# An edge network of a graph network: 32 short scans per stage become one long scan with a carry column

**Profile.** One profiled execution on the slowest core, in us unless ns is written; L12 is line 12 of the kernel. 1 busy time (PEld: TensorE's weight loads), 2 busy tenths in 40 slices (PEclk: granted clock), 3 DMA queues, 4 the chain that ended last, 5 costly groups with the idle time before them and its releaser, 6 DMA issues. The chain is left out here.

```text
span 13421.1 us, 105408 instructions
## 1 busy us (share of the span) xinstructions
PE 4434.2 (33%) x23122; PEld 2435.7 (18%) x23122; DVE 7476.4 (56%) x21857; ACT 1767.2 (13%) x5045; POOL 7803.9 (58%) x7658
## 2 busy tenths in 40 slices
PE   3557720001333331000012888888850000000551
PEld 2445510001222221000011333323220000000131
DVE  7998820153555553199923989999861111111654
ACT  0002200000110110000001333333320000000140
POOL 1677776645777774545535555555535777777102
PEclk9999999999999999999999999999985555555785
DMA  7224421131222223023211111111110111110642
GB/s 308 58 54 111 111 46 27 46 122 47 63 67 65 63 67 127 22 118 131 120 61 30 33 32 32 33 32 33 30 21 21 25 25 27 26 25 26 243 197 108
DMA packets 785580, 951.54 MB, mean 71 GB/s; under 512 B 582446, under 2 KB 696294, under 8 KB 760072
## 3 DMA queue, kind: packets, MB, share of 16 engines
q1 hardware_dynamic: 502214, 375.12, 9.8%
q10 hardware_dynamic: 40224, 396.02, 7.5%
q0 software_dynamic: 242944, 178.62, 6.5%
HBM read 513.38 MB, written 447.75 MB: 72 GB/s over the span
## 5 line engine op out<-in xcount | busy, mean ns | idle before, releaser
L505 POOL DMA_INDIRECT net_g_st<-tab,net_g_ix x1568 | 1507.9, 962 | 1193.0 <-DMA net_g_ix<-src_pad 706.9
L505 POOL DMA_INDIRECT sort_g_st<-table_rows,sort_g_ix x1568 | 1479.9, 944 | 810.4 <-issue 505.6
L1079 POOL DMA_INDIRECT perm<-pm_buf,pm_ix x1568 | 1520.4, 970 | 526.3 <-issue 496.4
L1136 POOL DMA_INDIRECT perm<-pm_buf,pm_ix x1568 | 1519.2, 969 | 516.6 <-issue 495.5
L1450 DVE TENSOR_TENSOR net_pr<-net_pp,net_hk 128x512 f32<-128x512 f32 x2352 | 1462.5, 680 | 235.9 <-PE net_pp L1551 211.6
L1121 DVE TENSOR_TENSOR_SCAN pm_buf<-keep_d,pm_buf,pm_in 128x28 f32<-128x28 f32 x1792 | 328.7, 261 | 1636.1 <-DMA pm_ix<-pos_i 1635.8
L974 DVE TENSOR_TENSOR_SCAN ws_acc<-keep_s,ws_state,ws_acc 128x98 f32<-128x98 f32 x2112 | 973.1, 542 | 20.5 <-POOL ws_acc L960 15.2
L452 PE MATMUL pm_rk_look<-pm_rk_run_sb,pm_rk_oh_hi_t 98*128 98x128 f32 x1568 | 571.4, 488 | 1184.0 <-DVE pm_rk_before L409 1168.7
L1551 PE MATMUL net_pp<-net_fT,wall 32*128 32x512 f32 x4704 | 898.0, 673 | 130.3 <-DVE net_pr L1450 124.4
L958 POOL TENSOR_TENSOR ws_acc<-ws_in,l_vals 128x3136 f32<-128x3136 f32 x64 | 502.2, 7847 | 536.7 <-ACTq L992 432.5
L1560 PE MATMUL net_py<-net_pr,sel 128*32 128x512 f32 x4704 | 785.6, 627 | 1.5 <-DVE net_pr L1450 1.5
(11 more groups left out here) (410 smaller groups left out, 11818.6 us busy)
## 6 DMA issues: line engine op xcount, KB each, us to landing
rowsS<-ws_acc ACTq DMA_DIRECT2D x16, 6468.0 KB, 16.7
fill_d<-sort_zero ACTq DMA_DIRECT2D x17, 3136.0 KB
sort_rk_krow<-key_rows ACTq DMA_DIRECT2D x56, 896.0 KB
pm_rk_krow<-key_rows ACTq DMA_DIRECT2D x56, 896.0 KB
perm<-pm_buf,pm_ix POOLq DMA_INDIRECT x3136
fill_s<-sort_zero ACTq DMA_DIRECT2D x10, 3136.0 KB
unpack_in<-perm SPq DMA_DIRECT2D x8, 3626.0 KB
ws_in<-perm SPq DMA_DIRECT2D x16, 1813.0 KB
```

What stands on the lines that cost most here:

```text
L505: g.indirect_dma_start(S.st[k][:, j, :], None, S.table, bass.IndirectOffsetOnAxis(ap=S.ix[k][:, j:j + 1], axis=0)).then_inc(S.s_rows[k], 16)
L1079: g.indirect_dma_start(out, bass.IndirectOffsetOnAxis(ap=ix[k][:, j:j + 1], axis=0), buf[k][:, j, :], None).then_inc(s_put[k], 16)
L1136: g.indirect_dma_start(out, bass.IndirectOffsetOnAxis(ap=ix[k][:, j:j + 1], axis=0), buf[k][:, j, :], None).then_inc(s_put[k], 16)
```

**Old kernel.**

| | before |
|---|---|
| time, median of 3 runs (lowest to highest) | 13404.33 us (13399.64 to 13420.98) |
| the profiled execution's own time | 13422.66 us |
| its span | 13421.1 us, 105408 instructions |
| busy: DVE | 7476.4 us (56%) |
| busy: POOL | 7803.9 us (58%) |
| busy: PE | 4434.2 us (33%) |
| busy: ACT | 1767.2 us (13%) |
| edge network in the span | about 7212 to 9920 us |
| in 8100 to 9600 us: PE, DVE, ACT, POOL busy | 1236, 1360, 590, 843 us of 1500 |

**Task.**

```python
def _forward(x, edge_src, edge_dst, edge_vec, emb, norm, W1, W2):
    xs = concat([x[edge_src, :8], x[edge_dst, :8]], axis=1)
    xv = concat([x[edge_src, 8:].reshape(E, 8, 3), x[edge_dst, 8:].reshape(E, 8, 3)], axis=1)
    y1, y2 = _sph(edge_vec)
    h = 2.0 ** 0.5 * relu(emb @ W1 / 10.0 ** 0.5)
    w = (h @ W2 / 16.0 ** 0.5).reshape(E, 7, MUL, MOUT)
    ...  # s_out, g_out, v_out: products of xs, xv, y1, y2 with w, edge by edge
    s_act = TANH_GAIN * tanh(s_out)
    gates = TANH_GAIN * tanh(g_out)
    edge_ftr = concat([s_act, (gates[:, :, None] * v_out).reshape(E, 24)], axis=1) * norm[:, None]
    return segment_sum(edge_ftr, edge_dst, num_segments=N)
```

**Patch.** The rows of the destination nodes are copied by ACT into a feature-major tile `hx` of 32 x 29 elements per partition, the flags into a tile `keep_h` of the same shape, and column 0 of each feature holds the last value of the stage before, with a flag of 0. One scan over all 928 elements then does what 32 scans did. The results are written feature-major into `rx` by DVE, scanned in the same way with flags in `keep_r`, and copied back into edge order by ACT before they are stored. The slots of these operations in the turns of DVE and ACT move, and so does the order in which SP waits for stores and loads.

```diff
@@ -1322,6 +1322,9 @@
         hd = [ph.sb(f"hd{k}", [P, SG, D]) for k in range(2)]
         F = [ph.sb(f"F{k}", [P, SG, FW]) for k in range(2)]
         t3 = ph.sb("t3", [P, SG, 16, 3])
+        hx = [ph.sb(f"hx{k}", [P, D, SG + 1]) for k in range(2)]
+        rx = [ph.sb(f"rx{k}", [P, D, SG + 1]) for k in range(2)]
+        keep_h, keep_r = ph.sb("keep_h", [P, D, SG + 1]), ph.sb("keep_r", [P, D, SG + 1])
         fT = [ph.sb(f"fT{k}", [FW, BE]) for k in range(2)]
         hk = [ph.sb(f"hk{k}", [P, BE]) for k in range(2)]
         pr = [[ph.sb(f"pr{k}_{j}", [P, BE]) for j in range(6)] for k in range(2)]
@@ -1329,11 +1332,10 @@
         o = [ph.sb(f"o{k}", [P, SG, NOUT]) for k in range(2)]
         u3 = ph.sb("u3", [P, SG, MOUT, 3])
         res = [ph.sb(f"res{k}", [P, SG, D]) for k in range(2)]
-        last = ph.sb("last", [P, D])
         pp = [ph.ps(f"pp{k}", [P, BE]) for k in range(6)]
         px, py = ph.ps("px", [P, BE]), ph.ps("py", [P, BE])
-        names = ("in", "xs", "cp", "emb", "dt", "F", "Fused", "of", "res", "out", "free")
-        s_in, s_xs, s_cp, s_emb, s_dt, s_F, s_Fu, s_of, s_res, s_out, s_free = ([ph.sem(f"{x}{k}") for k in range(2)] for x in names)
+        names = ("in", "hx", "xs", "rk", "rx", "cp", "emb", "dt", "F", "Fused", "of", "res", "out", "free")
+        s_in, s_hx, s_xs, s_rk, s_rx, s_cp, s_emb, s_dt, s_F, s_Fu, s_of, s_res, s_out, s_free = ([ph.sem(f"{x}{k}") for k in range(2)] for x in names)
         (s_own, s_tr, s_fT, s_P, s_H, s_h, s_pr, s_S, s_oT, s_B, s_pb, s_tanh, s_z) = (
             ph.sem(x) for x in ("own", "tr", "fT", "P", "H", "h", "pr", "S", "oT", "B", "pb", "tanh", "z"))
         pairs = STAGES // 2
@@ -1370,7 +1372,7 @@
                                  K.emb.rearrange("(p c w) -> p c w", p=P, w=10)[:, bass.ds((i * 2 + k) * SG, SG), :]).then_inc(s_emb[k], 16)
 
                 def store(i, k):
-                    sp.wait_ge(s_res[k], i + 1)
+                    sp.wait_ge(s_res[k], i + 2)
                     sp.dma_start(out[0:EP, :].rearrange("(p c) w -> p (c w)", p=P)[:, bass.ds((i * 2 + k) * (SG * D), SG * D)],
                                  res[k][:].rearrange("p c w -> p (c w)")).then_inc(s_out[k], 16)
                     sp.wait_ge(s_out[k], 16 * i + 16)
@@ -1381,15 +1383,15 @@
 
                     if left > 1:
                         load_rows(i + 1, 1)
+                    if left > 1:
+                        load_emb(i + 1, 0)
                     if not first:
                         store(i - 1, 1)
-                    if left > 1:
-                        load_emb(i + 1, 0)
                     if left > 2:
                         load_rows(i + 2, 0)
-                    store(i, 0)
                     if left > 1:
                         load_emb(i + 1, 1)
+                    store(i, 0)
 
                 sp.wait_ge(s_z, 1)
                 for k in range(2):
@@ -1409,23 +1411,25 @@
                 for k in range(2):
                     st.did(v.memset(F[k][:], 0.0))
                     v.sem_inc(s_of[k], 1)
-                st.step(v.tensor_copy(last[:], init))
+                for x in (keep_h, keep_r):
+                    st.did(v.memset(x[:, :, 0], 0.0))
+                st.did(v.memset(rx[1][:, :, SG], 0.0))
+                st.step(v.tensor_copy(hx[1][:, :, SG], init))
                 v.sem_inc(s_z, 1)
                 v.sem_inc(s_pr, 6)
-                st.step(v.memset(res[1][:, SG - 1, :], 0.0))
-
-                def hold(i, k, c0, c1):
-
-                    if c0 == 0:
-                        v.wait_ge(s_in[k], 16 * i + 16)
-                    for c in range(c0, min(c1, D)):
-                        st.did(v.tensor_tensor_scan(hd[k][:, :, c], O.keep[:, bass.ds((i * 2 + k) * SG, SG)], hd[k][:, :, c],
-                                                    last[:, c:c + 1], ALU.mult, ALU.add))
-
-                def held(i, k):
-
-                    st.settle()
-                    st.step(v.tensor_copy(last[:], hd[k][:, SG - 1, :]))
+                for k in range(2):
+                    v.sem_inc(s_rx[k], 1)
+                v.sem_inc(s_xs[1], 1)
+
+                def flat(x):
+
+                    return x[:].rearrange("p d c -> p (d c)")
+
+                def hold(i, k):
+
+                    v.wait_ge(s_hx[k], i + 1)
+                    st.step(v.tensor_copy(hx[k][:, :, 0], hx[1 - k][:, :, SG]))
+                    st.step(v.tensor_tensor_scan(flat(hx[k]), flat(keep_h), flat(hx[k]), 0.0, ALU.mult, ALU.add))
                     v.sem_inc(s_xs[k], 1)
 
                 def dots(i, k, part):
@@ -1466,25 +1470,21 @@
                         st.did(v.tensor_tensor(vv, vv, u3[:], ALU.add))
                     elif part == 2:
                         v.wait_ge(s_tanh, t + 1)
-                        v.wait_ge(s_free[k], i + 1)
-                        st.did(v.tensor_tensor(res[k][:, :, 0:8], ok[:, :, 0:8], gg, ALU.mult))
+                        v.wait_ge(s_res[k], i + 1)
+                        st.did(v.tensor_tensor(rx[k][:, 0:8, 1:].rearrange("p w c -> p c w"), ok[:, :, 0:8], gg, ALU.mult))
                         st.did(v.tensor_tensor(ok[:, :, 8:16], ok[:, :, 8:16], gg, ALU.mult))
                     else:
                         st.settle()
-                        st.did(v.tensor_tensor(res[k][:, :, 8:32].rearrange("p c (w i) -> p c w i", i=3), vv, gt, ALU.mult))
-
-                def run_sums(i, k, c0, c1):
-
-                    if c0 == 0:
-                        st.settle()
-                        v.sem_inc(s_of[k], 1)
-                    for c in range(c0, min(c1, D)):
-                        st.did(v.tensor_tensor_scan(res[k][:, :, c], O.keep[:, bass.ds((i * 2 + k) * SG, SG)], res[k][:, :, c],
-                                                    res[1 - k][:, SG - 1, c:c + 1], ALU.mult, ALU.add))
-
-                def run_summed(i, k):
+                        st.did(v.tensor_tensor(rx[k][:, 8:32, 1:].rearrange("p (w i) c -> p c w i", i=3), vv, gt, ALU.mult))
+
+                def run_sums(i, k):
+
+                    st.did(v.tensor_copy(rx[k][:, :, 0], rx[1 - k][:, :, SG]))
                     st.settle()
-                    v.sem_inc(s_res[k], 1)
+                    v.sem_inc(s_of[k], 1)
+                    v.wait_ge(s_rk[k], i + 1)
+                    st.step(v.tensor_tensor_scan(flat(rx[k]), flat(keep_r), flat(rx[k]), 0.0, ALU.mult, ALU.add))
+                    v.sem_inc(s_rx[k], 1)
 
                 def turn(i, k, less, more):
 
@@ -1493,30 +1493,25 @@
                     for b in range(NBLK):
                         products(i, k, b, 0, 4)
                         if more:
-                            if b < 3:
-                                hold(*to, 12 * b, 12 * b + 12)
-                            if b == 2:
-                                held(*to)
-                            if b in (4, 5):
-                                dots(*to, b - 4)
+                            if b == 1:
+                                hold(*to)
+                            if b in (3, 4):
+                                dots(*to, b - 3)
                         if less:
                             if b in (2, 3):
                                 outputs(*was, 2 * b - 4)
                                 outputs(*was, 2 * b - 3)
-                            if b >= 3:
-                                run_sums(*was, (0, 4, 12, 20)[b - 3], (4, 12, 20, 32)[b - 3])
+                            if b == 5:
+                                run_sums(*was)
                         products(i, k, b, 4, 6)
-                        if less and b == NBLK - 1:
-                            run_summed(*was)
-
-                hold(0, 0, 0, D)
-                held(0, 0)
+
+                hold(0, 0)
                 dots(0, 0, 0)
                 dots(0, 0, 1)
                 turn(0, 0, False, True)
                 turn(0, 1, True, True)
                 with v.Fori(0, pairs - 2) as i:
-                    st.loop(i, 2 * (D + 1 + 2 + 5 + D))
+                    st.loop(i, 2 * (2 + 2 + 5 + 2))
                     turn(i + 1, 0, True, True)
                     turn(i + 1, 1, True, True)
                 st.end_loop(pairs - 2)
@@ -1524,9 +1519,8 @@
                 turn(pairs - 1, 1, True, False)
                 for part in range(4):
                     outputs(pairs - 1, 1, part)
-                run_sums(pairs - 1, 1, 0, D)
-                run_summed(pairs - 1, 1)
-                st.step(v.tensor_copy(K.ends[:, 0:D], res[1][:, SG - 1, :]))
+                run_sums(pairs - 1, 1)
+                st.step(v.tensor_copy(K.ends[:, 0:D], rx[1][:, :, SG]))
 
             @block.tensor
             def _(pe):
@@ -1613,12 +1607,35 @@
                 act.sem_inc(s_pb, 1)
                 for k in range(2):
                     act.sem_inc(s_free[k], 1)
+                    act.sem_inc(s_res[k], 1)
                     act.sem_inc(s_cp[k], 1)
 
+                def wide_keep(out, t):
+
```

(40 more changed lines are left out.)

**After the run.** The edit cost 1.3% of the run time.

| | before | after |
|---|---|---|
| median of 4 runs | 13412.65 us | 13587.34 us |
| lowest to highest | 13399.64 to 13424.69 us | 13585.3 to 13590.36 us |
| ratio, 95% interval | | 1.0131 [1.0113, 1.0148] |

What follows compares the result with a forecast made beforehand. It took the waiting order of TensorE, ScalarE and DVE as binding as DVE's load: 40.2 + 6.5 + 1.8 = 48.5 us a stage against 48.0, times 56 about 30 us slower, 13435 us, likely 13290 to 13560.

Steps and rivals of the forecast that it cites:

- copies on the chain, little of them hidden: Edge network: ScalarE's copies between one block's results and the next features copy; 1.7 us cost TensorE 1.3, 0.4 hidden per block.
- first input copies: Edge-network stage: ScalarE's first group of input copies, ahead of a features copy, predicted to add 1.3 us per stage.
- seven undisturbed blocks: Edge-network stage: seven blocks at 5.74 us each, predicted as 40.2 us per stage before ScalarE's and DVE's extras.
- results copied back: Edge-network stage: ScalarE's copy of the scanned results back from feature order, predicted to add 0.9 us per stage.
- tanh, flags, rows: Edge-network stage: ScalarE's tanh, a keep-flag widening and the copy of rows into feature order, predicted to add 2.3 us.
- second input copies (from the new layout): Edge-network stage: ScalarE's second group of input copies, reading the feature-major tile, predicted to add 1.4 us per stage.
- flags for the results: Edge-network stage: ScalarE's widening of the keep flags for the results' scan, predicted to add 0.5 us per stage.
- doubling of the dot products: Edge-network stage: a small ScalarE extra, predicted to add 0.1 us per stage.
- DVE's fullest blocks, turn of the loop: Edge-network stage: blocks where DVE has most work, plus the loop's turn, estimated together to add 1.8 us per stage.
- TensorE's time was taken as fixed: Edge-network blocks: each undisturbed block taken as 5.74 us, with no term for a change of TensorE's clock.
- strided copies: ScalarE's copies of 896 elements into or out of feature order, each estimated at 1.3 us, against 0.9 for a widening.
- The strongest way to the other side: Copies hide in ScalarE's idle time, DVE the only limit: stage falls 4 us, run near 13180 us; chance of faster 0.34.

**Why the prediction was right about the direction and wrong about the size.**

The forecast was 13435 us, 30 us slower, with 13560 us as its upper bound; the kernel took 13587 us, 175 us slower.

**The cause.** The change moves work from DVE to ScalarE, and ScalarE does it in the one place where TensorE's chain waits for it. Per stage DVE's 64 short scans (12.1 us) became two long ones (4.2 us), but ScalarE got four copies of 896 elements (0.92, 0.96, 1.75 and 1.83 us), in its order ahead of the copy that hands the next block's features to TensorE. With the same copies moved behind that copy the kernel took 13227 us, 1.5% less than before the change instead of 1.3% more; so their place costs about 360 us, in two parts: TensorE waits for them, and behind these waits its clock falls (122 us, below). With 62 of the 64 short scans left out of the old kernel and no copies added it took 13224 us, so leaving them out was worth about 200 us.

**Right: copies on the chain, little of them hidden.** The prediction held that 1.7 us of copies lengthen a block by 1.3 us, though ScalarE is mostly idle. The first input copies, which did not change, cost 1.3 us afterwards too, and the new copies lengthen their blocks as well. The terms, in us per stage, with the measured ones from the run in which extra products kept TensorE's clock up (a block's length, from the transposes of its features to those of the next, less 5.74):

| step | predicted | measured |
|---|---|---|
| seven undisturbed blocks | 40.2 | 40.2 |
| results copied back | 0.9 | 1.3 |
| tanh, flags, rows | 2.3 | 2.7 |
| first input copies | 1.3 | 1.3 |
| second input copies (from the new layout) | 1.4 | 2.1 |
| flags for the results | 0.5 | 0.4 |
| doubling of the dot products | 0.1 | 0.0 |
| DVE's fullest blocks, turn of the loop | 1.8 | 0.9 |
| sum at full clock | 48.5 | 48.9 |
| TensorE's clock at half | not in the sum | 2.3 |
| stage | 48.5 | 51.2 |

That the sums at full clock lie 0.4 us apart is partly luck: ScalarE's copies cost 1.3 us more than forecast, and the term for DVE and the loop's turn was 0.9 us too large. What it measured, 0.9 us, is the scan of the results holding DVE's products: with most of the long scans left out too, that block falls from 6.66 to 5.67 us.

**Wrong, the step that failed: TensorE's time was taken as fixed.** The sum had seven blocks at 5.74 us, a length from a stretch at full clock, plus ScalarE's and DVE's terms, and none for TensorE's clock. But the waits of 1.66 and 1.00 us for the features copy, two blocks apart, are followed in nearly every stage by a stretch at the lower of the two clock levels, 1.2 GHz instead of 2.4: the sums take 2.78 us instead of 1.91, and the granted clock from 8100 to 9600 us is 0.93, against 0.96 before. With those waits filled by extra products whose result is thrown away, the granted clock was 1.00, and the time 13465 us, 1.0048 [1.0031, 1.0064] of before. So 122 us, 2.2 us per stage, of the changed kernel's time are the clock's, 0.8 of the 1.3%; without them the change would still have lost 0.5%, the copies' cost less what leaving out the short scans gave, and the time would have lain within the forecast's range. The old kernel's clock was not steady either (0.96), and no run shows what a steady one would have given it; so the 0.8 and the 0.5 part the changed kernel's loss, and are not a comparison of two kernels at the same clock. The Trainium skill says in "TensorE: Matmul & The Clock Gate", Part 1, that the gate follows how busy the engine has recently been; the trace agrees, in that the granted clock fell behind the waits and stayed up once they were filled.

**Wrong in a term: strided copies.** The copy of the rows was taken as 1.3 us and needed 1.75; the results' copy needed 1.83. On the chain that made 2.7 us instead of 2.3 (tanh, flags, rows) and 1.3 instead of 0.9 (results). Input copies of 224 elements went from 0.50 to 0.63 us when they read the feature-major tile, and with that the second group cost the chain 2.1 us instead of 1.4. The flag copies, which read in order, needed 0.92 and 0.96 us for the same 896 elements, close to the forecast's 0.9. "SBUF — State Buffer" of the Trainium skill, in the section on Door 1, says that memory lines are 16 bytes and that an access which goes to a new line each time pays for it; copies that step 128 or 116 bytes from one element to the next, at about 2.0 ns each against 1.0 to 1.1 ns, agree with that. DVE in turn was to get back 7.5 us a stage and got about 6.7 (busy 43.7 us a stage before and 37.0 after, from 8100 to 9600 us): its results now go out strided too, and two of its products take 1.36 and 0.54 us instead of 0.86 and 0.38.

**Half seen: the turn of the loop.** The old stages alternate between means of 46.0 and 50.4 us, once per turn of the loop of two stages, and the changed ones do not. The forecast kept a part of that as a cost (within its 1.8 us). If the longer stages come from the loop's turn, the end of the alternation gave the change about 2.2 us a stage, an estimate from these two means; no run shows it by itself.

**The strongest way to the other side** was that the copies hide in ScalarE's idle time, 13180 us. They did not in the order that the change gave them; with them moved behind the features copy the time was 13227 us.

**Not the cause: the long scans.** A scan of 2.1 us in one piece could hold DVE's products. With both scans cut to 29 elements the kernel took 13593 us, no less; with TensorE's waits filled, cutting them gave 61 us. At a steady clock they cost 1.0 us a stage, and they are not the main cause: with both in place, moving ScalarE's copies alone gave 360 us.

**What to carry to other kernels.**

An engine that is busy 40% of the time can still set the pace, if its work stands between one block's result and the next block's input; before moving work onto it, look in the timeline for the copy that another engine waits for, and put the new work behind it. Ask also whether the new waits let TensorE's clock fall: a run in which extra products fill the wait tells the wait's price from the clock's. Where a time does not move although work was left out, compare the granted clocks before you conclude that the work was free.

**What the runs showed of the hardware.**

- Three kernels with different work, the changed one, the one with its scans cut and the one with an extra product beside the others, all had stages of 51.2 us; what one block gained, others lost, with granted clocks of 0.92 to 0.94. At a granted clock of 1.00, cutting the scans gave 1.0 us a stage.
- Extra products on 32 rows of the array did not fill a wait of TensorE while products on other rows were still running: they ran beside those, and the wait of 1.65 us stayed. Extra products on all 128 rows ran after them and filled it, down to 0.27 us.
- DVE pays for a strided result: the product of gates and vectors, 672 elements, took 1,364 ns into the feature-major tile and 858 ns before (means of the two groups).
- The old kernel's DVE sat idle for 2.17 us at the loop's turn, though the last of TensorE's weight products before it had ended at 8622.31, a microsecond before DVE went on; and it moved more instruction packets. From the timeline and the page before, and the page after:

```profile
8621.72 0.59 PE L1551 MATMUL net_pp<-net_fT,wall 32*128 32x512 f32 x2
...
8623.30 2.48 DVE L1450 TENSOR_TENSOR net_pr<-net_pp,net_hk 128x512 f32<-128x512 f32 x4 [2.17 <-PE net_pp L1551]
...
q14 instruction: 178, 1.46, 0.0%
```

```profile
q14 instruction: 51, 0.42, 0.0%
```

With 62 of its 64 short scans per stage left out the old kernel moved 50 of these packets and did not alternate either. That the loop's longer instruction stream has to be loaded again at each turn would fit both, but it is not shown: no run took it apart.
